# Triangle products laid out by half of the heads, with v2 in half its columns and Wo in two blocks

## The chip, the core and the metric

One core of a Trainium2 chip runs the whole program. The metric is device time in microseconds (us), median of several runs. The engines are TensorE (PE, with its weight loads PEld), VectorE (DVE), ScalarE (ACT), GpSimd (POOL) and SyncE (SP), which here issues all DMAs.

## What is computed

Four layers in a row on an image of (2, 64, 64, 256) values in fp32: a triangle attention layer, a global attention layer, a second triangle layer with other weights, and a 3x3 depthwise convolution. Only the two triangle layers are touched:

```python
q = (x_in @ Wq).reshape(B, N, N, H, d_k)      # k, v1, v2 alike; B, N, H, d_k = 2, 64, 8, 32
scores = jnp.einsum('bilhd,bljhd->biljh', q, k) / np.sqrt(d_k)
att = jax.nn.softmax(scores, axis=2)          # over l
out = jnp.einsum('biljh,bilhd,bljhd->bijhd', att, v1, v2)
attn_out = out.reshape(B, N, N, E) @ Wo
h = _layer_norm(x_in + attn_out, ln_agg_g, ln_agg_b)
mlp = jax.nn.relu(h @ W1 + b1) @ W2 + b2
return _layer_norm(mlp + h, ln_out_g, ln_out_b)
```

The sum over l of att[i,l,j,h] v1[i,l,c] v2[l,j,c] has three factors. It is formed as an elementwise product of att and v2 and then, for each channel c, a small matmul with v1.

## The kernel before

A triangle layer loops over the two images of the batch; each goes through two stages, so that there are four of each stage in the program.

**The v2 stage** (lines 318 to 455) has 16 groups of four values of l. TensorE transposes the inputs (L344), makes v2 (L351), q and k of the next group (L366) and the scores (L379, 64 small matmuls). ScalarE copies v2 out of PSUM in four copies of 64 partitions x 512 (L405): two for odd and even l, each to both halves of the partitions, so that v2[(half, l), channel, j] stands twice in SBUF, each time in full (256 channels x 64 j). Two of the four copies cross from one half of the partitions to the other.

**The pair stage** (from L460) has 32 pairs of rows i. A partition is (row of the pair, l). What a pair needs is cut into 16 units of 16 channels, `UNITS = "DDDPDPDPDPDDPDPD"`: D0 to D9 are multiplied by VectorE (L755, 5 heads), P0 to P5 by GpSimd (L836, 3 heads), each 128 x 1024 elements, from v2 and the attention. VectorE reads the attention from a PSUM bank, GpSimd from a copy in SBUF. Each engine has two product buffers, so a product k waits until TensorE has read product k - 2 (`product_free`). TensorE then does unit u of the pair as 16 matmuls (L581; fp32 matmuls are two instructions each, so a unit is 32): the weights are 32 columns of `v1_diag` for one channel, in which the 16 columns of the partition's row hold v1 on a diagonal and the others zero; they add up into one PSUM bank OW, [32 partitions for c % 4, column (c // 64, j)].

The order on each engine is written out by hand for each pair n, with three pairs in flight. TensorE: units 0 and 1 of n; Wo of n - 1 (L596, four matmuls of 128x256, one for each 64 channels, since the O block of one row is masked to its 16 of 32 partitions); units 2 to 5; W2 and the residual of n - 2 (L607, L610); units 6 to 8; transposes of x of n + 1 (L620); units 9 and 10; transposes of the attention of n + 1 (L629); unit 11; Wv1 of n + 1 (L636); transposes of hn of n - 1 (L642); units 12 to 15; W1 of n - 1 (L652). VectorE: D0 to D3, the residual add (L773, waits for Wo), D4, D5, reciprocal and probabilities (L779, L782), two sets of statistics (L788 to L799; the second waits for W2), D6, D7, five small operations for the inverse roots (L806 to L816), D8, D9. ScalarE: relu (L671), eight Exp (L678), Sqrt (L689), x (L693), hn (L697), two copies of the attention (L703, L704), the output (L709), hT (L715), v1 for low channels into `v1_diag` (`put_v1(0)`, L742, two copies), the eviction of OW in two copies with row masks as scales (L727), v1 for high channels (`put_v1(1)`). GpSimd: P0 to P5, then two operations on the output (L849, L851).

Unit 0 waits for the eviction of OW of the pair before (`o_copy`) and for `v1_low`; the first unit of GpSimd's, unit 3, waits for `v1_high`. `put_v1(0)` waits until the units with the channels below 128 of the pair before (up to unit 11) are done.

Of the kernel before, what the change touches and what calls it, by code (L numbers as in the profile page):

```python
# [27 lines left out]
P = 128  # L28
# [9 lines left out]
HD = 5  # L38
HPOOL = H - HD
CU = 16  # L40
REGIONS = E // 64
# [130 lines left out]
def triangle_layer(nc, consts, x, w, out, name):  # L172

    with ExitStack() as ctx:
# [9 lines left out]
        wv1, wo = sb("wv1", [P, KC, E]), sb("wo", [P, REGIONS, E])  # L184
# [3 lines left out]
        row_mask = sb("row_mask", [P, 2])  # L188

        v2 = sb("v2", [P, E, N])  # L190
# [29 lines left out]
        o_sb = part(REGIONS * P).rearrange("p (k i j) -> p k i j", k=REGIONS, i=2)  # L220
# [13 lines left out]
        weights_in, mask_made, b1_mm, b1_made, b_made = (sem(k) for k in ("weights_in", "mask_made", "b1_mm", "b1_made", "b_made"))  # L234
# [12 lines left out]
        with nc.Block() as block:  # L247
            @block.gpsimd
            def _(pool):
                credit_share(pool, s.values(), 0)  # L250

            @block.scalar
            def _(act):
                credit_share(act, s.values(), 1)

            @block.sync
            def _(sp):
                credit_share(sp, s.values(), 2)

            @block.vector  # L260
            def _(dve):
                credit_share(dve, s.values(), 3)
                for i in range(2):
                    ins = nc.vector.tensor_reduce(row_mask[:, i:i + 1],
                                                  eye.rearrange("p (g i q) -> p i g q", g=4, i=2)[:, i], AX_XY, ALU.add)
                ins.then_inc(mask_made, 1)
                dve.wait_ge(mask_made, 1)
# [3 lines left out]
        with nc.Fori(0, B) as b:  # L271
# [13 lines left out]
            with nc.Block() as block:  # L285
# [5 lines left out]
                def _(sp):  # L291
# [12 lines left out]
                    def load_weights(sp):  # L304

                        for dst, src in ((wv1, w["Wv1"]), (w1, w["W1"]), (w2, w["W2"])):
                            sp.dma_start(dst[:, :, :], src.rearrange("(k p) n -> p k n", p=P)).then_inc(weights_in, 16)
                        wo_rows = w["Wo"].rearrange("(k q g) n -> g q k n", k=REGIONS, g=4)
                        for g in range(4):
                            for i in range(2):  # L310
                                rows = slice(32 * g + 16 * i, 32 * g + 16 * i + 16)
                                sp.dma_start(wo[rows, :, :], wo_rows[g]).then_inc(weights_in, 16)
                        for dst, src in ((agg_g, w["ln_agg_g"]), (agg_b, w["ln_agg_b"]), (b1, w["b1"]), (b2, w["b2"])):
                            sp.dma_start(dst[:, :], src.rearrange("(k p) -> p k", p=P), allow_slow_non_contiguous=True).then_inc(weights_in, 16)
                        for dst, src in ((out_g, w["ln_out_g"]), (out_b, w["ln_out_b"])):
                            sp.dma_start(dst[:, :], src.rearrange("(a n) -> a n", a=1).to_broadcast([P, E])).then_inc(weights_in, 16)
# [71 lines left out]
                def _(act):  # L388
                    def body(g, where):
# [6 lines left out]
                        if where is not None:  # L396
                            i, u = where
                            act.wait_ge(s["v2_mm"], after(g))

                            for odd in range(2):  # L400
                                of = v2_psum[N * odd:N * odd + N, :, :]
                                for twice in range(2):
                                    rows = slice(N * twice, N * twice + N)
                                    to = v2[rows, :, bass.ds((i * 2 + u) * 4, 4)].rearrange("p n (a b) -> p b n a", b=2)[:, odd]
                                    ins = nc.scalar.activation(to, of.rearrange("p a n -> p n a"), ACT.Copy)  # L405
                            ins.then_inc(s["v2_copy"], 1)
# [58 lines left out]
            LOW = P  # L465
            LAST_LOW = ORDINAL["D"][LOW // CU - 1]
# [7 lines left out]
            def first_channel(u):  # L474

                e = UNITS[u]
                return (0 if e == "D" else HD * D) + ORDINAL[e].index(u) * CU
# [48 lines left out]
            with nc.Block() as block:  # L526
# [36 lines left out]
                def _(pe):  # L563
                    def unit(n, u):
# [11 lines left out]
                        if u == ORDINAL["P"][0]:  # L576
                            pe.wait_ge(s["v1_high"], after(n))
                        for at_ in range(CU):
                            c = first_channel(u) + at_
                            region, g = c // N, c % 4  # L580
                            mm = nc.tensor.matmul(psum[32 * g:32 * g + 32, OW, region * N:region * N + N],  # L581
                                                  v1_diag[:, c * 32:c * 32 + 32], src[:, at_ * N:at_ * N + N],
                                                  start=(u == 0 and at_ < 4), stop=(u == NU - 1 and at_ >= CU - 4),
                                                  skip_group_check=True)
                        mm.then_inc(s["unit_mm"], 1)

                    def body(n, prep, units, dense, last, i):
# [4 lines left out]
                        if dense:  # L592
                            pe.wait_ge(s["o_copy"], after(prv))
                            pe.wait_ge(s["hT_copy"], after(prv - 1))
                            for k in range(REGIONS):
                                mm = nc.tensor.matmul(psum[:, Y, 0:E], o_sb[:, k].rearrange("p i j -> p (i j)"), wo[:, k, :],  # L596
# [28 lines left out]
                        if prep:  # L625
                            pe.wait_ge(s["probs_ready"], after(nxt))
                            a_bank = psum[:, T, :].rearrange("p (t r j) -> p t r j", t=2, r=R)
                            for r in range(R):
                                mm = nc.tensor.transpose(a_bank[:, :, r, :], probs[:, r * P:r * P + P], eye)  # L629
# [34 lines left out]
                def _(act):  # L664
                    def body(n, prep, units, dense, last, i):
# [8 lines left out]
                        if prep:  # L674
                            act.wait_ge(s["a_copy"], after(nxt - 1))
                            for c in range(2 * R):
                                r, ii = divmod(c, 2)
# [40 lines left out]
                        if prep:  # L718
                            act.wait_ge(s["v1_mm"], after(nxt))
                            act.wait_ge(s["v1_diag_zero"], b + 1 + CREDIT)  # L720
                            act.wait_ge(s["unit_mm"], after(nxt - 1, NU, LAST_LOW + 1))
                            put_v1(0).then_inc(s["v1_low"], 1)
                        if units:
                            act.wait_ge(s["unit_mm"], after(n, NU))
                            act.wait_ge(s["wo_mm"], after(n - 1))
                            for ii in range(2):
                                ins = nc.scalar.activation(o_sb[:, :, ii, :],  # L727
                                                           psum[:, OW, 0:E].rearrange("p (k j) -> p k j", k=REGIONS),
                                                           ACT.Copy, scale=row_mask[:, ii:ii + 1])
                            ins.then_inc(s["o_copy"], 1)  # L730
# [4 lines left out]
                    def put_v1(upper):  # L735

                        for ii in range(2):
                            rows = slice(N * ii, N * ii + N)
                            first = v1_diag[rows, LOW * 32 * upper + 16 * ii:]
                            to = bass.AP(first.tensor, first.offset,  # L740
                                         [list(first.ap[0]), [64 * 32, 2], [4 * 32 + 1, 16], [32, 4]])
                            ins = nc.scalar.activation(to, psum[rows, V, E + LOW * upper:E + LOW * upper + LOW].rearrange(  # L742
                                "p (k q g) -> p k q g", k=2, g=4), ACT.Copy)
# [5 lines left out]
                def _(dve):  # L749
                    def unit(n, k):  # L750
                        c = k * CU
                        if k == 0:
# [3 lines left out]
                                                psum[:, A[n.slot], (c // D) * N:(c // D + 1) * N].unsqueeze(1).to_broadcast([P, CU, N]),  # L756
# [72 lines left out]
                def _(pool):  # L829
                    def unit(n, k):  # L830
                        c = HD * D + k * CU
                        h = c // D - HD
# [23 lines left out]
        clear(nc, [weights_in, mask_made, b1_mm, b1_made, b_made, *s.values()])  # L856
# [712 lines left out]
```

## Time and profile before

| | |
|---|---|
| median of 3 runs | 4985.59 us (4985.35 to 4988.38) |
| span of the profiled execution | 4988.1 us |
| TensorE matmul | 4651.0 us busy, 93% |
| TensorE weight loads | 3933.8 us, 79% |
| VectorE | 3491.5 us, 70% |
| ScalarE | 2487.4 us, 50% |
| GpSimd | 2173.7 us, 43% |
| L581, units' matmuls | 65536 instructions |
| L596, Wo | 1024 instructions, mean 392 ns from start to modelled end |

The profile is of one execution. Matmuls are pipelined: the next one starts before the modelled end of the one before, so what a matmul costs in a dense run is the distance between starts. Busy shares over the whole span mix stages with different limits; the timeline of one stage tells more. In a timeline, instructions of one kind that follow each other are merged, with their count behind an x, and the idle time before them and what ended it stand in brackets.

### The profile page before, as it was taken

How to read it: one execution, taken by the hardware profiler on the slowest of the kernel's cores; microseconds unless marked ns; L12 is line 12 of the kernel's file. 1: busy time of each engine (PE TensorE's matmuls, PEld its weight loads, DVE VectorE, ACT ScalarE, POOL GpSimd, SP SyncE). 2: the span in 40 equal slices, each digit the busy share in tenths (PEclk: the TensorE clock that was granted, in tenths of full speed). 3: DMA queues.
4: the chain of work that ended last, by engine and by line, in shares of the span. 5: the costliest groups of instructions: out<-in, count | busy, mean ns of one | idle time of the engine just before them, and what ended most of it. 6: DMA issues, size and time to landing. Idle time of an engine off the chain costs nothing. (4 is left out here: it accounts for less than half of the span.)

```text
span 4988.1 us, 212806 instructions
## 1 busy us (share of the span) xinstructions
PE 4651.0 (93%) x88656; PEld 3933.8 (79%) x88656; DVE 3491.5 (70%) x5701; ACT 2487.4 (50%) x6296; POOL 2173.7 (44%) x1145
## 2 busy tenths in 40 slices
PE   8899978999969999999899999998899978999967
PEld 7788867788846888888578888887788867888866
DVE  3788853888855666666656666663788853888866
ACT  4567645666623333333233333334567645666633
POOL 0799950899942000000310000000699950899930
PEclk9999989999979999999999999999999989999988
DMA  3000021000022000000210000003000022000012
GB/s 92 19 23 24 23 56 54 22 23 24 23 63 70 16 13 16 16 16 13 83 35 16 16 15 13 16 11 92 18 24 23 24 55 55 22 23 24 23 60 84
DMA packets 190095, 166.81 MB, mean 33 GB/s; under 512 B 26576, under 2 KB 184784, under 8 KB 189904
## 3 DMA queue, kind: packets, MB, share of 16 engines
q1 hardware_dynamic: 189904, 164.14, 11.0%
q8 instruction: 135, 2.21, 0.2%
q14 instruction: 56, 0.46, 0.0%
HBM read 113.74 MB, written 50.33 MB: 33 GB/s over the span
## 5 line engine op out<-in xcount | busy, mean ns | idle before, releaser
L836 POOL TENSOR_TENSOR tri_work<-tri_v,tri_work 128x1024 f32<-128x1024 f32 x768 | 1802.3, 2378 | 163.1 <-PE tri_psum L581 160.5
L755 DVE TENSOR_TENSOR tri_work<-tri_v,tri_psum 128x1024 f32<-128x1024 f32 x1280 | 1506.4, 1217 | 219.4 <-PE tri_psum L581 199.4
L581 PE MATMUL tri_psum<-tri_work 128*32 128x64 f32 x65536 | 1105.9, 221 | 41.2 <-issue 18.3
L581 PEld LDWEIGHTS tri_psum<-tri_work 128*32 128x32 f32 x65536 | 964.7, 110 | 199.4 <-issue 108.2
L1277 ACT ACTIVATE global_work<-global_psum 128x512 f32<-128x512 f32 x512 | 306.1, 598 | 995.8 <-PE global_psum L1236 995.8
L1255 PE MATMUL global_psum<-global_v_parts,global_pT_high 128*128 128x512 f32 x2048 | 767.5, 410 | 5.1 <-DVE global_pT_low L1336 4.6
L1355 POOL TENSOR_TENSOR global_work<-global_work,global_bp 128x256 f32<-128x256 f32 x64 | 45.9, 738 | 1569.6 <-DVE global_work L1312 1558.8
L1318 DVE TENSOR_REDUCE global_work<-global_work 128x1 f32<-128x512 f32 x512 | 349.4, 682 | 432.2 <-ACT global_work L1277 432.2
L1258 PE MATMUL global_psum<-global_v_parts,global_pT_low 128*128 128x256 f32 x2048 | 573.6, 280 | 0.0
L1255 PEld LDWEIGHTS global_psum<-global_v_parts,global_pT_high 128*128 128x128 f32 x2048 | 384.4, 188 | 97.1 <-DVE global_pT_low L1336 20.2
L1236 PE MATMUL global_psum<-global_k_high,global_q_high 128*128 128x512 f32 x1024 | 419.5, 410 | 15.3 <-DVE global_q_low L1295 12.6
L1236 PE MATMUL global_psum<-global_k_high,global_q_low 128*128 128x512 f32 x1024 | 406.1, 397 | 0.0
L1236 PE MATMUL global_psum<-global_k_low,global_q_high 128*128 128x512 f32 x1024 | 405.0, 396 | 0.0
L1258 PEld LDWEIGHTS global_psum<-global_v_parts,global_pT_low 128*128 128x128 f32 x2048 | 387.8, 189 | 2.8
L1336 DVE TENSOR_TENSOR global_pT_low<-global_psum,global_pT_high 128x512 fp32r<-128x512 f32 x512 | 354.0, 691 | 17.6
L169 DVE CAST global_pT_high<-global_psum 128x512 fp32r<-128x512 f32 x512 | 349.8, 683 | 23.0 <-PE global_psum L1246 23.0
L1283 ACT ACTIVATE global_work<-global_work 128x1024 f32<-128x1024 f32 x256 | 291.4, 1141 | 75.9 <-DVE global_work L1324 75.9
L689 ACT ACT_TABLE_LOAD x120 | 154.0, 1283 | 330.8 <-DVE tri_psum L799 330.7
L678 ACT ACTIVATE tri_psum<-tri_scores,tri_neg_max 128x64 f32 (+1 forms) x1024 | 307.1, 300 | 11.7 <-PEq L285 10.3
L1246 PE MATMUL global_psum<-eye,global_work 128*128 128x128 f32 x2048 | 306.3, 272 | 3.8 <-ACT global_work L1283 3.8
L1246 PEld LDWEIGHTS global_psum<-eye,global_work 128*128 128x128 f32 x2048 | 253.3, 140 | 65.3 <-ACT global_work L1283 4.6
L843 POOL MEMSET tri_work<- 128x8192 f32 x4 | 27.7, 6927 | 629.5 <-POOLq L285 629.5
(136 smaller groups left out, 7341.4 us busy)
## 6 DMA issues: line engine op xcount, KB each, us to landing
tri_work<-in_x SPq DMA_DIRECT2D x192, 128.0 KB, 2.1
tri_work<-x SPq DMA_DIRECT2D x192, 128.0 KB, 2.1
x<-tri_work SPq DMA_DIRECT2D x128, 128.0 KB, 1.7
tri_work<-in_x SPq DMA_DIRECT2D x128, 64.0 KB, 2.2
global_work<-x SPq DMA_DIRECT2D x16, 512.0 KB, 4.6
xn<-global_work SPq DMA_DIRECT2D x16, 512.0 KB, 4.9
qT<-global_work SPq DMA_DIRECT2D x32, 256.0 KB, 2.2
global_work<-qT SPq DMA_DIRECT2D x64, 128.0 KB, 2.2
```

Source lines behind the costliest of these rows:

```text
L169: return lib.tensor_copy(to, of)
L581: mm = nc.tensor.matmul(psum[32 * g:32 * g + 32, OW, region * N:region * N + N], v1_diag[:, c * 32:c * 32 + 32], src[:, at_ * N:at_ * N + ...
L678: ins = nc.scalar.activation(psum[:, T, c * N:c * N + N], scores_i[:, r, bass.ds((i + 1) * 2 + ii, 1), :].rearrange("p a l -> p (a l)"), A ...
L755: nc.vector.tensor_tensor(prod_d[k % 2].rearrange("p (d j) -> p d j", d=CU), v2[:, c:c + CU, :], psum[:, A[n.slot], (c // D) * N:(c // D + ...
L836: nc.gpsimd.tensor_tensor(prod_p[k % 2].rearrange("p (d j) -> p d j", d=CU), v2[:, c:c + CU, :], a_sb[n.slot][:, h * N:(h + 1) * N].unsque ...
L1236: mm = nc.tensor.matmul(psum[:, SB[c % 2], :], q_part[:, nxt.slot, k, :], k_part[:, k, keys], start=(k == 0 and at_ == 0), stop=(k == KC - ...
L1246: mm = nc.tensor.transpose(psum[:, TB[c % 2], t * P:t * P + P], rows[n.slot][:, c * BANK + t * P:c * BANK + (t + 1) * P], eye)
L1255: nc.tensor.matmul(psum[:, O[n.slot], :], pT_high[:, c % PT_SLOTS, t * P:t * P + P], v_parts[:, kt, :], start=(kt == 0), stop=False, skip_ ...
L1258: mm = nc.tensor.matmul(psum[:, O[n.slot], 0:E], pT_low[:, c % PT_SLOTS, t * P:t * P + P], v_high[:, kt, :], start=False, stop=(kt == KT - ...
L1277: nc.scalar.activation(rows[nxt.slot][:, c * BANK:(c + 1) * BANK], psum[:, SB[c % 2], :], ACT.Copy).then_inc(s["scores_copy"], 1)
L1318: nc.vector.tensor_reduce(maxima[:, c:c + 1], rows[nxt.slot][:, c * BANK:(c + 1) * BANK], AX_X, ALU.max).then_inc(s["chunk_max"], 1)
L1336: nc.vector.tensor_tensor(pT_low[:, c % PT_SLOTS, :], psum[:, TB[c % 2], :], pT_high[:, c % PT_SLOTS, :].bitcast(F32), ALU.subtract).then_ ...
```

## The change

A partition becomes (half of the heads, l) in place of (row of the pair, l). Channel c = 128 k + 64 h + m (k, h of 0, 1) belongs to half h. v2 holds 128 channels in each half of the partitions instead of 256, and its four copies are of 64 x 256. The 16 units of a pair are then 2 rows x 8 blocks of 16 local channels: D0 to D5 and P0, P1 are of the first row, D6 to D9 and P2 to P5 of the second. Their sizes, engines and order stay. The weights of a unit's matmul hold v1 of one row, for both halves, and the result has all 32 partitions used by both; its columns are (k, row, j). So the eviction of OW is one copy without masks, and Wo is two matmuls with 128 full rows. The masks and the two reductions that made them go. v1 is put into `v1_diag` by row instead of by channel: still two copies of 64 x 128 each time, of which one now crosses partition halves. `v1_low` then waits for the units up to 8, and `v1_high` is needed from unit 7 on.

```diff
-        wv1, wo = sb("wv1", [P, KC, E]), sb("wo", [P, REGIONS, E])
+        wv1, wo = sb("wv1", [P, KC, E]), sb("wo", [P, KC, E])
-        v2 = sb("v2", [P, E, N])
+        v2 = sb("v2", [P, CH, N])
...
-                        wo_rows = w["Wo"].rearrange("(k q g) n -> g q k n", k=REGIONS, g=4)
+                        wo_rows = w["Wo"].rearrange("(k h q g) n -> g h q k n", k=REGIONS, h=2, g=4)
...
-                                of = v2_psum[N * odd:N * odd + N, :, :]
-                                for twice in range(2):
-                                    rows = slice(N * twice, N * twice + N)
-                                    to = v2[rows, :, bass.ds((i * 2 + u) * 4, 4)].rearrange("p n (a b) -> p b n a", b=2)[:, odd]
-                                    ins = nc.scalar.activation(to, of.rearrange("p a n -> p n a"), ACT.Copy)
+                                of = v2_psum[N * odd:N * odd + N, :, :].rearrange("p a (k h m) -> p h k m a", h=2, m=64)
+                                for h in range(2):
+                                    rows = slice(N * h, N * h + N)
+                                    to = v2[rows, :, bass.ds((i * 2 + u) * 4, 4)].rearrange(
+                                        "p (k m) (a b) -> p b k m a", m=64, b=2)[:, odd]
+                                    ins = nc.scalar.activation(to, of[:, h], ACT.Copy)
...
+            D_CHANNELS = [(0, CU * k) for k in range(6)] + [(1, CU * k) for k in range(4)]
+            P_CHANNELS = [(0, 3 * D + CU * k) for k in range(2)] + [(1, 2 * D + CU * k) for k in range(4)]
+            HEADS = [(0, 0), (0, 1), (0, 2), (1, 0), (1, 1), (1, 2), (1, 3), (0, 3)]
...
-                        if u == ORDINAL["P"][0]:
+                        if u == FIRST_SECOND_ROW:
                             pe.wait_ge(s["v1_high"], after(n))
+                        row, first = channels_of(u)
                         for at_ in range(CU):
-                            c = first_channel(u) + at_
-                            region, g = c // N, c % 4
-                            mm = nc.tensor.matmul(psum[32 * g:32 * g + 32, OW, region * N:region * N + N],
-                                                  v1_diag[:, c * 32:c * 32 + 32], src[:, at_ * N:at_ * N + N],
+                            c = first + at_
+                            to, g = ((c // 64) * 2 + row) * N, c % 4
+                            at_diag = (row * CH + c) * 32
+                            mm = nc.tensor.matmul(psum[32 * g:32 * g + 32, OW, to:to + N],
+                                                  v1_diag[:, at_diag:at_diag + 32], src[:, at_ * N:at_ * N + N],
...
                             for k in range(REGIONS):
-                                mm = nc.tensor.matmul(psum[:, Y, 0:E], o_sb[:, k].rearrange("p i j -> p (i j)"), wo[:, k, :],
+                                mm = nc.tensor.matmul(psum[:, Y, 0:E], o_sb[:, k, :], wo[:, k, :],
...
-                            for r in range(R):
-                                mm = nc.tensor.transpose(a_bank[:, :, r, :], probs[:, r * P:r * P + P], eye)
+                            for row in range(2):
+                                for lo in range(2):
+                                    at_, other = HEADS.index((row, lo)), HEADS.index((row, 2 + lo))
+                                    block = (row * 2 + lo) * P
+                                    mm = nc.tensor.transpose(a_bank[:, at_:other + 1:other - at_, :],
+                                                             probs[:, block:block + P], eye)
...
-                                r, ii = divmod(c, 2)
+                                ii, r = c // 4, 2 * (c % 2) + c // 2 % 2
...
-                            for ii in range(2):
-                                ins = nc.scalar.activation(o_sb[:, :, ii, :],
-                                                           psum[:, OW, 0:E].rearrange("p (k j) -> p k j", k=REGIONS),
-                                                           ACT.Copy, scale=row_mask[:, ii:ii + 1])
-                            ins.then_inc(s["o_copy"], 1)
+                            nc.scalar.activation(o_sb, psum[:, OW, 0:E].rearrange("p (k n) -> p k n", k=REGIONS),
+                                                 ACT.Copy).then_inc(s["o_copy"], 1)
...
-                        for ii in range(2):
-                            rows = slice(N * ii, N * ii + N)
-                            first = v1_diag[rows, LOW * 32 * upper + 16 * ii:]
+                        of = psum[N * row:N * row + N, V, E:2 * E].rearrange("p (k h q g) -> p h k q g", h=2, q=16, g=4)
+                        for h in range(2):
+                            first = v1_diag[N * h:N * h + N, CH * 32 * row + 16 * h:]
```

`REGIONS` falls from 4 to 2 with it.

## Rows read from the trace of the kernel before

**Rows 1.** Busy time by engine (count of instructions) in the steady pairs.

```profile
core 0: us, PE busy (x) PEld busy (x) DVE busy (x) ACT busy (x) POOL busy (x), PEclk, DMA share, GB/s
...
249.45:631.65 382.20, 382.20 (x12882) 330.92 (x12881) 336.45 (x508) 264.52 (x828) 355.75 (x185) 1.00 0.08 24
```

**Rows 2.** Timeline of TensorE's matmuls in one steady pair.

```profile
start us, us, engine line op out<-in xcount [idle before <-releaser]
...
409.68 1.10 PE L581 MATMUL tri_psum<-tri_work 128*32 128x64 f32 x64
410.71 1.99 PE L596 MATMUL tri_psum<-tri_wo,tri_work 128*128 128x256 f32 x8
412.63 1.99 PE L581 MATMUL tri_psum<-tri_work 128*32 128x64 f32 x128
414.56 1.99 PE L607 MATMUL tri_psum<-tri_w,tri_work 128*128 128x256 f32 x8
416.39 0.61 PE L610 MATMUL tri_psum<-eye,tri_work 128*128 128x128 f32 x4
...
418.77 1.10 PE L581 MATMUL tri_psum<-tri_work 128*32 128x64 f32 x64
...
421.94 0.38 PE L642 MATMUL tri_psum<-eye,tri_work 128*128 128x128 f32 x2
422.25 2.13 PE L581 MATMUL tri_psum<-tri_work 128*32 128x64 f32 x128
...
426.29 0.42 PE L581 MATMUL tri_psum<-tri_work 128*32 128x64 f32 x15
```

**Rows 3.** Timeline of VectorE in the same pair: D2 and D3, add, D4 and D5, D6 and D7.

```profile
410.40 2.35 DVE L755 TENSOR_TENSOR tri_work<-tri_v,tri_psum 128x1024 f32<-128x1024 f32 x2 [1.25 <-PE tri_psum L581]
412.74 0.43 DVE L773 TENSOR_TENSOR tri_psum<-tri_psum,tri_work 128x256 f32<-128x256 f32 x1
413.35 2.35 DVE L755 TENSOR_TENSOR tri_work<-tri_v,tri_psum 128x1024 f32<-128x1024 f32 x2 [0.18 <-PE tri_psum L581]
...
417.72 2.35 DVE L755 TENSOR_TENSOR tri_work<-tri_v,tri_psum 128x1024 f32<-128x1024 f32 x2
```

**Rows 4.** Timeline of GpSimd in the same pair: P2 to P5.

```profile
413.84 9.38 POOL L836 TENSOR_TENSOR tri_work<-tri_v,tri_work 128x1024 f32<-128x1024 f32 x4 [1.07 <-PE tri_psum L581]
```

**Rows 5.** Timeline of ScalarE in the same pair: hn, v1, O, v1.

```profile
420.98 0.57 ACT L697 ACTIVATE tri_work<-tri_psum,tri_small 128x256 f32<-128x256 f32 x1 [1.26 <-DVE tri_small L816]
...
423.14 0.82 ACT L742 ACTIVATE tri_work<-tri_psum 64x128 f32<-64x128 f32 x2
424.44 0.84 ACT L727 ACTIVATE tri_work<-tri_psum,tri_row_mask 128x256 f32<-128x256 f32 x2 [0.49 <-PE tri_psum L581]
425.17 0.79 ACT L742 ACTIVATE tri_work<-tri_psum 64x128 f32<-64x128 f32 x2
```

**Rows 6.** Timeline in the first pair: D2 on VectorE, unit 2 on TensorE.

```profile
159.29 1.22 DVE L755 TENSOR_TENSOR tri_work<-tri_v,tri_psum 128x1024 f32<-128x1024 f32 x1 [0.20 <-PE tri_psum L581]
...
160.57 0.64 PE L581 MATMUL tri_psum<-tri_work 128*32 128x64 f32 x30 [0.77 <-DVE tri_work L755]
```

**Rows 7.** v2 stage: timeline of a steady and the last group; durations of L405.

```profile
81.38 3.62 PE L366 MATMUL tri_psum<-tri_work 128*128 128x256 f32 x16
81.69 2.46 ACT L405 ACTIVATE tri_v<-tri_psum 64x512 f32 x4 [1.71 <-PE tri_psum L351]
84.93 0.91 PE L379 MATMUL tri_psum<-tri_work 32*64 32x64 f32 x64
...
141.90 2.41 ACT L405 ACTIVATE tri_v<-tri_psum 64x512 f32<-64x512 f32 x4 [2.08 <-PE tri_psum L351]
144.45 1.28 PE L379 MATMUL tri_psum<-tri_work 32*64 32x64 f32 x64 [2.59 <-ACT tri_v L405]
...
L405 ACT ACTIVATE tri_v<-tri_psum x43: 600/606/619, 59.6 to 136.4; 64x512 f32 x39, 64x512 f32<-64x512 f32 x4
```

**Rows 8.** Timeline of TensorE at the end of the first pair stage.

```profile
693.43 1.89 PE L596 MATMUL tri_psum<-tri_wo,tri_work 128*128 128x256 f32 x8
```

## Prediction before the run

> **What bounds the kernel now.** I read the stages first, then one pair in the order of time on each engine, then the waits at the ends of the stages. The triangle layers run four stages of pair steps. In the middle of the first one TensorE's matmuls are busy all of 382.20 us at a granted clock of 1.00, GpSimd 355.75 us (93%), VectorE 336.45 us (88%), ScalarE 264.52 us (69%) [rows 1]. The pair repeats exactly: unit 0 starts at 409.68 and again at 426.29, a period of 16.61 us [rows 2]. The reader is to see that TensorE has no gap in between: units 0 and 1, Wo, units 2 to 5, W2 with the residual, units 6 to 8, and so on, each starting where the one before it ends. VectorE and GpSimd wait for TensorE: VectorE 1.25 us before its third product and 0.18 us before its fifth [rows 3], GpSimd 1.07 us before its third [rows 4]. So TensorE bounds the pair, but the other two have only 1.4 and 1.1 us to spare, and they are tied to it in both directions, since a product buffer is free when TensorE has read it. I write T for the start of unit 0, D0 to D9 and P0 to P5 for the products of VectorE and GpSimd, u0 to u15 for TensorE's units.
>
> **What the change removes and adds, part by part.** Products stay as they are: 16 units of 128x1024, 10 on VectorE and 6 on GpSimd, 16 matmuls each, in the same order on every engine. Only which (row, channel) a unit is changes.
>
> Wo: two matmuls of 128x256 instead of four. They are eight instructions now, from 410.71 to 412.63, 1.92 us or 0.24 us each [rows 2]; four go, so 0.96 us of TensorE's 16.61 us is taken off, on the path, in every pair. W2's run has eight of the same shape, from 414.56 to 416.39, 0.23 us each [rows 2], so the bounds are 0.92 and 0.96 us; I take Wo's own.
>
> Where that stall goes. With u2 ready to run 0.96 us earlier, what is late next? VectorE's D2 may not start before u0 has been read: it starts at T + 0.72, D3 ends at T + 3.07 [rows 2, 3]. None of this moves with Wo. Then VectorE runs through its fixed list (residual add, D4, D5, reciprocal, probabilities, two statistics, D6). Its only wait for what Wo held up is the 0.18 us before D4 [rows 3]; the rest is back to back, with pauses of its own that no TensorE work ends. Of that 0.18 us between none and all can go, since an instruction after the add also needs its own start; I take half, 0.09. Statistics 2 wait for W2's result, which ends with the residual at 416.39 + 0.61 = T + 7.32 now and, with u4 late by 0.18 (below), 0.78 us earlier after, so that they wait only for VectorE itself. So D6 starts at T + 8.04 - 0.09 = T + 7.95 and lasts 1.22 us [rows 3, 6]. TensorE starts on a product 0.055 us after its end (in the first pair D2 ends at 159.29 + 1.22 = 160.51, and u2 starts at 160.57 [rows 6]). So u10, which reads D6, starts no earlier than T + 9.23. On TensorE's side alone: u9 starts at 418.77 = T + 9.09 and u10 a unit later, at T + 9.57 (a unit is 0.48, a quarter of the 1.93 us from 412.63 to 414.56); after, that less 0.96, plus what u4 waits for D3. D3 ends at T + 3.07, so u4 starts at T + 3.13 at best, where TensorE could have at 412.63 + 2 x 0.48 - 0.96 = T + 2.95: 0.18. So T + 8.79. VectorE is later by 0.4 us, and sets the pair.
>
> From u10 to the next T nothing is taken off but one thing: the run u12 to u15 takes 2.13 us where an unhindered one takes 1.99 [rows 2]. That is u14 waiting for P5, which ends at 413.84 + 9.38 = 423.22 [rows 4]. After, u3 and with it P2 come 0.96 us earlier against T and u14 only 0.48, so this 0.13 us goes. Now u10 starts at 419.25 and T' is 426.29, 7.04 us; after, 6.91.
>
> Sum for a pair: 9.23 + 6.91 = 16.14 us, against 16.61: 0.47 to 0.48 saved, half of what Wo gives. With no part of the 0.18 us it is 0.39, with all of it 0.57.
>
> The other edits of a pair. ScalarE evicts O once instead of twice: 0.84 us becomes about 0.47. It ends at 425.28 and TensorE asks for it at 426.29 [rows 2, 5], so 1.0 us of slack hides it: nothing. If that cover were gone it would be a gain of 0.37 us. v1's second half is now asked for by unit 7 and not by unit 3; it is written by 425.17 + 0.79 = 425.96, before u0 of the pair starts [rows 2, 5]: nothing. v1's first half waits for unit 8 rather than 11, but it stands behind the product with Wv1, which follows unit 11 anyway: nothing. The hn transposes wait for ScalarE's hn, 420.98 + 0.57 = T + 11.87, 0.09 less after; TensorE comes there at T + 12.26 - 0.48 = T + 11.78 plus the handover, so this is just level and may cost 0.05 us. Exp in another order and the four transposes with another stride are the same instructions.
>
> The v2 stage. ScalarE's four copies shrink from 64x512 to 64x256. In the steady groups they end at 81.69 + 2.46 = 84.15 and the scores start at 84.93 behind 3.62 us of q and k products [rows 7]: hidden, nothing; uncovered it would be 0.8 us for each of 64 groups. In the last group nothing hides them: the scores wait 2.59 us and start 0.14 us after the copies' end [rows 7]. Copies of 64x128 take 0.40 us each [rows 5], of 64x512 0.60; for 64x256 I take 0.40 between them (bounds 0.40 and 0.50), 0.8 us saved for each of 4 stages. The masks' two reductions and half of Wo's bytes (8 DMAs as before) lie in the start of a layer beside the first loads; I cost them at nothing, at most 1 us for a layer.
>
> The end of a stage. The last Wo starts at once behind W1 and all that follows hangs on it [rows 8]: the whole 0.96 us.
>
> The sum: 31 pairs x 0.48 = 14.9, plus 0.96, plus 0.8, is 16.7 us for each of 4 stages, 67 us. The profiled execution has a span of 4988.1 us, 2.5 us over the median of 4985.59; 4988.1 - 67 = 4921 in its terms, and 4985.6 - 67 = 4919 for the median.
>
> **The rivals.** (1) All of Wo's time comes back. Then the pair would be bound by GpSimd's loop: P2 to P5 9.38, handover 0.05, u14 (423.28) to T' 3.01, T' to P2 4.16 - 0.96 = 3.20, in sum 15.64 us; TensorE alone would need 16.61 - 0.96 - 0.13 = 15.52. 0.97 x 31 + 1.8 is 32 us for each stage: 4858. For it: TensorE is busy all the time now. Against it: VectorE's list from D2 to D6 is 7.3 us that Wo does not hold up. Chance 0.08.
>
> (2) A smaller gain, 0.05 to 0.35 us for a pair: the hn wait, or a handover dearer than 0.055 us, as where a unit waits behind a transpose. With the ends of the stages 13 to 50 us: 4972 to 4935. Chance 0.13, more of it near the lower times.
>
> (3) No gain. TensorE would have room for Wo as it is, because its weight loads are busy only 330.92 of 382.20 us, 87%, below GpSimd's 93% [rows 1], and GpSimd would hold the pair at 16.61 us: 4985. Against it: the matmuls stand end to end, and the waits of both other engines end with a matmul in every pair [rows 3, 4]. Chance 0.04. The Trainium skill (Perfetto Trace Analysis, section Identifying the Most-Contended Engine) has this as a rule: matmul busy time tells little of how loaded TensorE is, the busy share of its weight loads more, and the engine with the highest share is the contended one.
>
> (4) Slower. v1's copies now cross halves of the partitions (row 0 from partitions 0 to 63 into both halves). Two of them must end before u0: now at 423.14 + 0.82 = 423.96, 2.33 us ahead of T' [rows 2, 5]. Each would have to take 1.2 us more than its 0.40 before that decides. If each took 2.0 us, ScalarE's 69% of 16.6 us, 11.5 us, would grow by 6.4 to 17.9 us, and the pair with it: 1.3 x 124 = +160 us, 5146. Against: v2's copies, of which half cross, last 600 to 619 ns alike [rows 7]. Chance 0.03.
>
> **How the numbers follow.** The forecast has 0.72, by 0.39 to 0.57 us for a pair: 4907 to 4930. The range reaches up into rival 2, to 4945, and down to 4885, halfway to rival 1, for handovers that are shorter than read; left out are rivals 1, 3 and 4 and the end of 2, under 0.2. A measurement of this kernel tells about 0.2%, 10 us, from no change. Faster by more: 0.72 + 0.08 + 0.12 = 0.92; within: 0.04 and the rest of 2, 0.05; slower 0.03.
>
> **What would show it.** In the profile after: a period of 16.14 us in the steady pairs; Wo's run x4 and about 1 us; the 0.18 us wait before D4 and GpSimd's 1.07 us largely gone; TensorE waiting about 0.2 us at u4 and 0.4 us at u10, both for VectorE's product; no wait at u14; the v2 stage at 7.5 us a group as before. It is wrong if the period is 15.7 or less (VectorE's list is shorter than read), if TensorE shows no wait for VectorE, if the granted clock of the steady stretch falls from 1.00, or if ScalarE's copies of v1 last over 1.2 us.

## The result and the profile after

The changed kernel takes 4881.6 us (median of 4 runs, 4876.8 to 4884.7) against 4986.5 us for the one before: ratio 0.9786, 95% interval 0.9774 to 0.9798, 105 us less. Run again later beside other kernels it took 4876.5 us, ratio 0.9779 (0.9766 to 0.9792). The forecast was 4919 us with a range of 4885 to 4945: right in sign, but the gain forecast (67 us) is 38 us too small, and 4881.6 lies below the range. The profiled execution has a span of 4878.2 us, 109.9 less than the 4988.1 of before.

Busy time in the steady pairs of the first pair stage, to set beside [rows 1] (columns as there):

```profile
core 0: us, PE busy (x) PEld busy (x) DVE busy (x) ACT busy (x) POOL busy (x), PEclk, DMA share, GB/s
246.30:624.56 378.26, 378.26 (x13346) 327.01 (x13345) 344.06 (x530) 268.01 (x840) 371.33 (x193) 1.00 0.08 25
```

GpSimd is now busy 98% of the time (93% before), VectorE 91% (88%); the granted clock is 1.00 as before. The timeline of TensorE's matmuls in one steady pair, to set beside [rows 2] (L587 is the unit, L602 Wo, L613 and L616 W2 and the residual, L653 the hn transposes, L663 W1):

```profile
start us, us, engine line op out<-in xcount [idle before <-releaser]
...
414.09 1.10 PE L587 MATMUL tri_psum<-tri_work 128*32 128x64 f32 x64
415.12 1.13 PE L602 MATMUL tri_psum<-tri_wo,tri_work 128*128 128x256 f32 x4
416.18 2.14 PE L587 MATMUL tri_psum<-tri_work 128*32 128x64 f32 x128
418.25 1.99 PE L613 MATMUL tri_psum<-tri_w,tri_work 128*128 128x256 f32 x8
420.08 0.61 PE L616 MATMUL tri_psum<-eye,tri_work 128*128 128x128 f32 x4
...
422.46 1.10 PE L587 MATMUL tri_psum<-tri_work 128*32 128x64 f32 x64
423.49 0.66 PE L639 MATMUL tri_psum<-eye,tri_work 128*128 128x128 f32 x4
...
425.94 1.99 PE L587 MATMUL tri_psum<-tri_work 128*32 128x64 f32 x128
...
429.85 0.77 PE L587 MATMUL tri_psum<-tri_work 128*32 128x64 f32 x40
```

T is again the start of unit 0, and T' that of the pair after. Unit 0 starts at T = 414.09 and at T' = 429.85: the period is 15.76 us, 0.85 less than before, where 16.14 was forecast. Wo takes 416.18 - 415.12 = 1.06 us where it took 1.92, so 0.86 is gone and not 0.96. Units 12 to 15 run in 1.99 us, without the wait at u14. The run of units 2 to 5 takes 2.14 where it took 1.99: from its start to the start of W2 it is 2.07 us against 1.93, so 0.14 us has come in, with a wait at u4. It is as long as what went at u14, where the run of units 12 to 15 took 2.06 us up to W1 before (422.25 to 424.31 in the trace of before) and takes 1.92 now. There is none at u10: units 9 and 10 take 1.03 us up to the transposes, as before. VectorE's timeline of the same pair, beside [rows 3]:

```profile
414.81 2.35 DVE L763 TENSOR_TENSOR tri_work<-tri_v,tri_psum 128x1024 f32<-128x1024 f32 x2 [1.11 <-PE tri_psum L587]
417.08 0.42 DVE L781 TENSOR_TENSOR tri_psum<-tri_psum,tri_work 128x256 f32<-128x256 f32 x1
417.41 2.34 DVE L763 TENSOR_TENSOR tri_work<-tri_v,tri_psum 128x1024 f32<-128x1024 f32 x2
419.67 0.19 DVE L787 RECIPROCAL tri_small<-tri_small 128x8 f32<-128x8 f32 x1
419.90 0.69 DVE L790 TENSOR_TENSOR tri_work<-tri_psum,tri_small 128x512 f32<-128x512 f32 x1
420.51 0.42 DVE L796 BATCH_NORM_STATS2 tri_small<-tri_psum 128x6 f32<-128x256 f32 x1
420.85 0.41 DVE L799 BATCH_NORM_STATS2 tri_small<-tri_psum 128x6 f32<-128x256 f32 x1
...
421.52 2.35 DVE L763 TENSOR_TENSOR tri_work<-tri_v,tri_psum 128x1024 f32<-128x1024 f32 x2
```

D2 starts at T + 0.72 as forecast, but D6 at T + 7.43 and not at T + 7.95. The list from D2 to D6 lasts 6.71 us; before, it lasted 417.72 - 410.40 = 7.32 [rows 3]. The reader is to see where the 0.61 us went: from D2 to the add 2.27 us instead of 2.34; from the add to D4 0.33 instead of 0.61; from D4 to D6 4.11 instead of 4.37, and 0.23 of these 0.26 us are at the second set of statistics. It starts 0.34 us after the first set now, while the first is still on record as running (0.42). In the profile before it came later:

```profile
416.46 0.42 DVE L788 BATCH_NORM_STATS2 tri_small<-tri_psum 128x6 f32<-128x256 f32 x1
417.03 0.43 DVE L791 BATCH_NORM_STATS2 tri_small<-tri_psum 128x6 f32<-128x256 f32 x1
```

That is 0.57 us after the first, a pause of 0.15 us with no releaser named beside it. But it starts 0.03 us after the end of W2's residual, 416.39 + 0.61 = 417.00 [rows 2]: it was a wait for TensorE, and in the table of waits of that stretch it is named in 10 of 18 pairs. GpSimd and ScalarE, beside [rows 4, 5]:

```profile
417.39 9.38 POOL L844 TENSOR_TENSOR tri_work<-tri_v,tri_work 128x1024 f32<-128x1024 f32 x4 [0.21 <-PE tri_psum L587]
```

```profile
409.01 0.56 ACT L708 ACTIVATE tri_work<-tri_psum,tri_small 128x256 f32<-128x256 f32 x1 [1.26 <-DVE tri_small L824]
...
411.17 0.83 ACT L750 ACTIVATE tri_work<-tri_psum 64x128 f32<-64x128 f32 x2
412.24 0.38 ACT L737 ACTIVATE tri_work<-tri_psum 128x256 f32<-128x256 f32 x1 [0.24 <-PE tri_psum L587]
412.65 0.82 ACT L750 ACTIVATE tri_work<-tri_psum 64x128 f32<-64x128 f32 x2
```

GpSimd's wait before P2 fell from 1.07 to 0.21 us. The waits of the kernel before, from 300 to 600 us, have one more row for the 18 pairs there, which the changed kernel has no longer: TensorE waits for GpSimd's product once in each pair, at u14.

```profile
PEld tri_psum L581 <- POOL tri_work L836: 3.0, 18, 0.2
```

The eviction of O takes 0.38 us and not 0.84; v1's copies, of which one in two now crosses the halves, take 0.83 and 0.82 us for two, as before.

In the v2 stage the last group's copies and the scores behind them, beside [rows 7]:

```profile
141.65 1.55 ACT L402 ACTIVATE tri_v<-tri_psum 64x256 f32<-64x256 f32 x4 [2.08 <-PE tri_psum L347]
...
143.34 0.90 PE L375 MATMUL tri_psum<-tri_work 32*64 32x64 f32 x64 [1.73 <-ACT tri_v L402]
```

Four copies take 1.55 us instead of 2.41, and the scores 0.90 us instead of 1.28, as the granted clock of their stretch is 1.00 (143.3 to 144.3) and was 0.50 before (144.4 to 145.8), the lower of the two levels. TensorE had been idle for 1.73 us ahead of them and for 2.59 us before the change.

Where the 110 us of the profiled executions are, summed over the four stages: 27 steady periods in each, 448.7 us before and 425.6 after, give 92 us. The first two and the last two periods of a stage, from Wo to Wo, give 1 us in sum. The v2 stages are 7 us shorter from their first to their last scores, of which 0.86 us each is the last group's wait for the copies; the rest is in the first groups, where TensorE waits for input DMAs, and differs from run to run. From the last scores to the first Wo it is 2 us, of which 0.38 us each is the scores' own time at the higher clock. The stretches ahead of the first scores give 6 us, and what follows the last Wo of all, with the convolution, 1 us.

### The profile page after: what moved, and what is told of

It is laid out like the page before. It is cut to its first block and busy times, and to the rows that moved or that the text cites. A ratio compares the mean times of both kernels' runs of the same rounds, so it can differ in the third digit from the quotient of the medians.

```text
span 4878.2 us, 211646 instructions
## 1 busy us (share of the span) xinstructions
PE 4541.5 (93%) x88144; PEld 3832.1 (79%) x88144; DVE 3454.6 (71%) x5697; ACT 2387.2 (49%) x6168; POOL 2174.4 (45%) x1145
## 5 line engine op out<-in xcount | busy, mean ns | idle before, releaser
L587 PE MATMUL tri_psum<-tri_work 128*32 128x64 f32 x65536 | 1111.7, 221 | 47.5 <-issue 27.3
L587 PEld LDWEIGHTS tri_psum<-tri_work 128*32 128x32 f32 x65536 | 968.6, 110 | 207.6 <-issue 81.3
```

Source lines behind the costliest of these rows:

```text
L587: mm = nc.tensor.matmul(psum[32 * g:32 * g + 32, OW, to:to + N], v1_diag[:, at_diag:at_diag + 32], src[:, at_ * N:at_ * N + N], start=(u = ...
```

## The experiments

The theory after the result, A: of the change only Wo's two matmuls count in a steady pair, and what then holds the pair is unit 0, D2 and D3 on VectorE, unit 4, and TensorE's own work behind it: D3 ends at 414.81 + 2.35 = T + 3.07 and TensorE takes it 0.055 us later, and from u4 on TensorE has no wait for the rest of the pair (15.76 - 3.13 = 12.63 us). The rivals: B, other edits have a part in the gain; C, TensorE's own work bounds the pair; D, GpSimd's loop does; and the theory of the prediction, in which D6 does. The periods below are from one start of Wo to the next in a steady pair.

**Wo alone.** The kernel before, with two of its four Wo matmuls:

```diff
-                            for k in range(REGIONS):
+                            for k in range(2):
                                 mm = nc.tensor.matmul(psum[:, Y, 0:E], o_sb[:, k].rearrange("p i j -> p (i j)"), wo[:, k, :],
-                                                      start=(k == 0), stop=(k == REGIONS - 1))
+                                                      start=(k == 0), stop=(k == 1))
```

> The kernel before with two of its four Wo matmuls for each pair and nothing else of the change (channels 128 to 255 are left out of the product with Wo). Theory A (of the whole change only the two Wo matmuls count in a steady pair, and the pair is then held by unit 0, D2, D3, unit 4 and TensorE's own work behind it): period 15.76 us as in the changed kernel, time 3 to 4 us above it, since the shorter v2 copies of the last group are missing: 4885 us. Theory B (ScalarE's single eviction of O, the later wait for v1's second half or the new layout give part of the gain): period above 15.9, time above 4900 us.

Measured 4885.9 us, ratio 0.9803 (0.9787 to 0.9819). Timeline of TensorE:

```profile
398.16 1.13 PE L596 MATMUL tri_psum<-tri_wo,tri_work 128*128 128x256 f32 x4
...
413.93 1.13 PE L596 MATMUL tri_psum<-tri_wo,tri_work 128*128 128x256 f32 x4
414.99 2.14 PE L581 MATMUL tri_psum<-tri_work 128*32 128x64 f32 x128
```

The period is 15.77 us, with the same 2.14 us for units 2 to 5. The four instructions that went are the whole gain of the steady pairs. That it is as large as TensorE's saving (0.86) is a coincidence: 0.14 us came back at u14 and 0.14 went at u4. B has nothing left there.

**Wo put back.** The changed kernel with its Wo done twice:

```diff
-                            for k in range(REGIONS):
+                            for k in (0, 1, 0, 1):
```

> The changed kernel with its two Wo matmuls done twice (the second time restarts the sum, so the result is the same). Theory A: the pair goes back to 16.6 us (TensorE's own 16.5 us, GpSimd's loop from P2 to P2 9.38 + 0.05 + 3.0 + 4.16 = 16.6), time 4978 to 4983 us. Theory B (other edits give part of the gain): below 4970 us.

Measured 4970.3 us, ratio 0.9970 (0.9959 to 0.9981). Timeline of TensorE:

```profile
405.35 1.99 PE L602 MATMUL tri_psum<-tri_wo,tri_work 128*128 128x256 f32 x8
...
421.97 1.99 PE L602 MATMUL tri_psum<-tri_wo,tri_work 128*128 128x256 f32 x8
```

The period is 16.62 us again. The time is 14 us below that of before and 8 below the expectation. None of that is in the steady pairs (27 periods last 448.6 us against 448.7). In the profiled execution 4.8 us are the last groups of the v2 stages, and 5.3 lie in the time from the first to the second group's scores, which varies. So B holds outside the steady pairs: 14 us here, and 6 to 9 us as the difference between the 98.9 us that two Wo matmuls alone gained and the 104.8 and 107.6 us of the whole change (the intervals of these ratios overlap). The 4.8 us of the v2 copies are accounted for; the rest is not tied to an edit.

**One Wo matmul less.**

```diff
-                            for k in range(REGIONS):
+                            for k in range(1):
                                 mm = nc.tensor.matmul(psum[:, Y, 0:E], o_sb[:, k, :], wo[:, k, :],
-                                                      start=(k == 0), stop=(k == REGIONS - 1))
+                                                      start=True, stop=True)
```

> The changed kernel with one Wo matmul instead of two (local channels 64 to 127 of each half are left out of the product with Wo). Another 0.48 us of TensorE's work is gone in every pair. Theory A (VectorE's D3, tied to unit 0, releases unit 4 at T + 3.13 us, whatever stands before it): the steady period stays 15.76 us; only the ends of the stages gain, 4 x 0.5 to 1 us: 4878 us. Theory C (TensorE's own work bounds the pair): 0.48 x 124 = 60 us less, 4822 us.

Measured 4870.6 us, ratio 0.9776 (0.9759 to 0.9792), where the changed kernel has 0.9786 and 0.9779. Timeline of TensorE:

```profile
409.33 0.70 PE L602 MATMUL tri_psum<-tri_wo,tri_work 128*128 128x256 f32 x2
410.29 2.23 PE L587 MATMUL tri_psum<-tri_work 128*32 128x64 f32 x128 [0.27 <-DVE tri_work L763]
...
425.09 0.70 PE L602 MATMUL tri_psum<-tri_wo,tri_work 128*128 128x256 f32 x2
```

The period stays at 15.76 us. The reader is to see that the next units did not come earlier by the half that was taken off: u2 waits for D2, and the run of units 2 to 5 is 2.23 us long, since u4 waits for D3. C falls: in the changed kernel TensorE is busy in the whole stretch by the profile's measure (378.26 of 378.26 us), and still its own work doesn't bound the pair. As u2 and with it u3 come 0.1 us earlier here, GpSimd's loop (below) has 0.1 us of slack, so it is VectorE's loop that holds 15.76. The median is 7 us below the expectation; the period has no part in that, and the first groups of this execution's v2 stages are 6 us shorter than the changed kernel's.

**O evicted twice.**

```diff
+                            nc.scalar.activation(o_twice, psum[:, OW, 0:E].rearrange("p (k n) -> p k n", k=REGIONS),
+                                                 ACT.Copy)
                             nc.scalar.activation(o_sb, psum[:, OW, 0:E].rearrange("p (k n) -> p k n", k=REGIONS),
```

> The changed kernel with ScalarE's eviction of O done twice, the first time into a tile that nobody reads: two copies as before the change. Theory A: the eviction is needed only by the next unit 0, about 1 us later, so no change, 4881 us within 5. Theory B: it is on the path, 0.4 us for each pair, about +50 us.

Measured 4871.3 us, ratio 0.9774 (0.9758 to 0.9790); period 15.76 us, as theory A has it; the median is 10 us below the 4881 expected, where 5 were allowed, with the same period. ScalarE's two evictions take 0.66 us, and nothing waits for them:

```profile
410.85 0.38 ACT L738 ACTIVATE tri_work<-tri_psum 128x256 f32<-128x256 f32 x1 [0.23 <-PE tri_psum L588]
411.13 0.38 ACT L740 ACTIVATE tri_work<-tri_psum 128x256 f32<-128x256 f32 x1
```

**A longer list on VectorE between D2 and D6.**

```diff
                         if dense:
                             dve.wait_ge(s["h0_ready"], after(prv))
+                            nc.vector.bn_stats(small[:, 72:78], h0)
                             nc.vector.bn_stats(stats1, h0).then_inc(s["stats1"], 1)
```

> The changed kernel with one more statistics operation on VectorE (a second bn_stats of the same 128x256 tile into unused columns), between the probabilities and D6: 0.34 us more in VectorE's list from D2 to D6. Theory A: D6 is ready 0.13 us before TensorE comes to unit 10, so 0.2 us of the 0.34 show: period 15.97, about +25 us, 4906 us. The theory of the prediction (D6 holds the pair already): +0.34 x 124 = +42 us, 4924 us. Theory C (TensorE alone bounds): no change.

Measured 4899.1 us, ratio 0.9828 (0.9812 to 0.9845), 7 us below theory A's 4906 and 25 below the 4924 of the prediction's theory. Timeline of TensorE:

```profile
400.67 1.13 PE L602 MATMUL tri_psum<-tri_wo,tri_work 128*128 128x256 f32 x4
...
408.01 1.33 PE L587 MATMUL tri_psum<-tri_work 128*32 128x64 f32 x64
409.27 0.66 PE L639 MATMUL tri_psum<-eye,tri_work 128*128 128x128 f32 x4
...
416.66 1.13 PE L602 MATMUL tri_psum<-tri_wo,tri_work 128*128 128x256 f32 x4
```

The period is 15.99 us, 0.23 more, and now units 9 and 10 take 1.26 us up to the transposes instead of 1.03: the wait that the prediction had put there appears when VectorE's list is 0.34 us longer. In the changed kernel D6 has about 0.1 us of slack. Its chain is the right one and was taken too long.

**More product buffers.** The room that v2 gave up allows five buffers for VectorE (10 products a pair, so that a buffer belongs to the same unit in every pair) and three for GpSimd (6 products):

```diff
-                units = ORDINAL[engine]
-                if k >= 2:
-                    return after(n, NU, units[k - 2] + 1)
-                return after(n - 1, NU, units[len(units) + k - 2] + 1)
+                units, depth = ORDINAL[engine], DEPTH[engine]
+                if k >= depth:
+                    return after(n, NU, units[k - depth] + 1)
+                return after(n - 1, NU, units[len(units) + k - depth] + 1)
...
-        prod_d = [part(CU * N) for _ in range(2)]
+        prod_d = [part(CU * N) for _ in range(5)]
```

Five for VectorE alone:

> The changed kernel with five product buffers for VectorE instead of two, in the room that v2 gave up: D2 and D3 no longer wait for units 0 and 1 of their pair. Theory A: the wait of unit 4 for D3 goes, and the pair falls to GpSimd's loop, 9.38 + 0.05 + 3.0 + 3.2 = 15.62 us, 0.14 less: 4864 us. Theory C (unit 4 does not count, TensorE's work does): no change, 4881 us.

Measured 4871.8 us, ratio 0.9766 (0.9750 to 0.9782). TensorE and GpSimd:

```profile
407.14 2.13 PE L589 MATMUL tri_psum<-tri_work 128*32 128x64 f32 x128
...
411.18 1.10 PE L589 MATMUL tri_psum<-tri_work 128*32 128x64 f32 x64
412.21 1.13 PE L604 MATMUL tri_psum<-tri_wo,tri_work 128*128 128x256 f32 x4
413.27 1.99 PE L589 MATMUL tri_psum<-tri_work 128*32 128x64 f32 x128
```

```profile
398.73 9.39 POOL L846 TENSOR_TENSOR tri_work<-tri_v,tri_work 128x1024 f32<-128x1024 f32 x4 [0.21 <-PE tri_psum L589]
...
414.49 2.37 POOL L846 TENSOR_TENSOR tri_work<-tri_v,tri_work 128x1024 f32<-128x1024 f32 x1 [0.21 <-PE tri_psum L589]
```

The wait for D3 is gone (units 2 to 5 run in 1.99 us), but the period is 15.75 us: u14 waits for P5 again (2.13 us for units 12 to 15). GpSimd's loop runs from the start of P2 over P5, u14, the next T' and u3 to the next P2, since P2 needs the buffer that u3 reads. It is 9.39 + 0.05 + 3.01 (u14 to T') + 3.31 (T' to P2, 411.18 to 414.49) = 15.76, not the 15.62 expected, as Wo's run saved 0.86 and not 0.96. So in the changed kernel two loops tie, VectorE's through u0 and u4 and GpSimd's through u3 and u14, both at 15.76. The median, 4871.8 us, is 8 us above the 4864 expected: this expectation was wrong by the mis-sized Wo.

Three for GpSimd alone, five and three together, and the changed kernel itself, side by side:

> As with five buffers for VectorE, and three instead of two for GpSimd, so that P2 no longer waits for unit 3. Theory A: TensorE's own work is left, 15.76 less the 0.2 us that it still waits: period 15.55, close to GpSimd's own 15.5 us: 4856 us. If GpSimd's own work holds the pair instead, 15.5 to 15.6 as well; if the waits only move to another place, 15.76 and 4881 us.

> The changed kernel as it is, beside the two that follow, on the same chip: period 15.76 us, 4875 to 4882 us. Every theory expects this.

> The changed kernel with three product buffers for GpSimd instead of two and VectorE's two as they are. Theory A (D3 releases unit 4): period 15.76 us, no change. Theory D (since VectorE's five buffers alone did not shorten the period, GpSimd's loop through unit 3 is the bound in the changed kernel already): period 15.69 as with both, 9 us less.

> Five buffers for VectorE and three for GpSimd, as before, now beside the changed kernel itself: period 15.69 us, TensorE's own work with no wait in it; with 0.07 us for each of 124 pairs and about 2 us at the start of each stage, where VectorE runs ahead of TensorE, 10 to 18 us less than the changed kernel: 4860 to 4870 us.

With three for GpSimd alone the time is 4872.3 us, ratio 0.9779 (0.9765 to 0.9792), beside 4876.5 us, 0.9779 (0.9766 to 0.9792), of the changed kernel: no change. The period is 15.76 us, and the wait at u4 is still there:

```profile
395.16 1.13 PE L604 MATMUL tri_psum<-tri_wo,tri_work 128*128 128x256 f32 x4
396.22 2.14 PE L589 MATMUL tri_psum<-tri_work 128*32 128x64 f32 x128
...
410.92 1.13 PE L604 MATMUL tri_psum<-tri_wo,tri_work 128*128 128x256 f32 x4
```

With both it is 4859.3 us, ratio 0.9741 (0.9725 to 0.9757), and 4858.9 us, 0.9738 (0.9725 to 0.9751), the second time: 18 us less than the changed kernel on the same chip. Timeline of TensorE with both:

```profile
410.56 1.13 PE L604 MATMUL tri_psum<-tri_wo,tri_work 128*128 128x256 f32 x4
411.62 1.99 PE L589 MATMUL tri_psum<-tri_work 128*32 128x64 f32 x128
...
421.24 1.99 PE L589 MATMUL tri_psum<-tri_work 128*32 128x64 f32 x128
...
426.18 1.13 PE L604 MATMUL tri_psum<-tri_wo,tri_work 128*128 128x256 f32 x4
```

The period is 15.62 us, and both runs of four units take 1.99 us: no unit waits for a product, and this is TensorE's own work. Either loop alone holds 15.76, and each hides what the other's removal would give. The 15.55 expected for the first run took 0.2 us off for TensorE's waits, which are worth 0.14. The 15.69 expected for the second was taken from starts of VectorE's reciprocal that don't repeat evenly; from Wo to Wo it is 15.62. This kernel is faster than both kernels of the change.

## Why the prediction was right and wrong, step by step

- *TensorE bounds the pair before, the other two have 1.4 and 1.1 us to spare*: half right. Wo's matmuls were on the path, as the kernel before with two of them shows. But TensorE's own work is 15.62 us with all buffers, and 0.86 more with the longer Wo is 16.48, not 16.61. The last 0.14 us was u14's wait for P5, which stands in the waits of each of 18 pairs. With P2 waiting for u3 and u14 for P5, GpSimd's loop, 9.38 + 0.05 + 3.01 + 4.16 = 16.60 us, was the period. Its 1.07 us of idle time at P2 lay inside this loop and was no slack. (The kernel before was not run with more buffers, so this rests on the sums.)
- *Wo's four instructions are worth 0.96 us*: mis-sized, 0.86. The run of eight lasted 1.92 us to the next unit, the run of four 1.06. In both, the first instruction takes 0.32 us to the next start and the last 0.31, and those between 0.21 to 0.22. The four that went are of those between; a mean over the run (0.24) spreads the two dear ones over all. The lower bound, 0.92 from W2's mean, had the same flaw.
- *What is late next is VectorE's fixed list from D2 to D6, 0.4 us behind TensorE at u10*: **this is the step that failed.** D2 starts at T + 0.72 as said, but the list lasts 6.71 us and not 7.23. "With pauses of its own that no TensorE work ends" was wrong: the 0.15 us before the second statistics was a wait for W2, which the prediction named a sentence later and put at nothing. It was worth 0.23 us, with the overlap that two long instructions of VectorE otherwise have; before D4 0.28 us went and not 0.09, and before the add 0.07. The bound for the time before D4, 0 to 0.18, was too narrow, as it left the overlap out. D6 then comes 0.1 us before TensorE; the longer list shows that the chain itself is real.
- *u4 waits 0.18 us for D3*: right in place. The run of units 2 to 5 is 0.14 us longer (with the 0.10 us by which Wo is dearer, 0.08 was due), but the prediction took it as covered by the wait at u10. It is one of the two loops that hold the pair. One Wo matmul less moved nothing.
- *P5's wait at u14 goes*: right, 2.13 us became 1.99. GpSimd's loop, which rival 1 had at 15.64 us, is 15.76.
- *The sum of 0.48 us for a pair, in 31 pairs*: 0.85 in the steady ones. 27 periods of each stage had it, 92 us in sum where the forecast counts 52. The other four of each stage gave 1 us in sum where it counts 8, and everything outside them 17 us where it counts 7. The last two misses nearly cancel, which is luck.
- *The eviction of O, v1's order, Exp and transposes at nothing*: right, shown for the eviction; for the others by the kernel before with two Wo matmuls, whose period is that of the changed one. The wait for hn that might cost 0.05 us did not come: hn is done at 409.57, 11.24 us after the start of its pair, and TensorE comes to its transposes at T + 11.54.
- *v2 stage 0.8 us*: the copies gave 0.86 us, and the scores 0.38 more at the higher clock level. Steady groups unchanged, as said. The stretches ahead of the first scores, costed at nothing to 1 us for a layer, gained 6 us in sum. The smaller load of Wo is not shown as the cause: the kernel before with two Wo matmuls loads all of Wo and gained 7 us there.
- *Rival 1 (all of Wo's time)* at 4858 us is where the kernel comes only with more buffers, 4859. *Rivals 2 and 3* fell. The rule behind rival 3 is that of the Trainium skill (Perfetto Trace Analysis, section Identifying the Most-Contended Engine). The trace does not bear out what it would have meant here: weight loads were busy 87% against GpSimd's 93%, and leaving out four instructions of TensorE for each pair gave 99 us alone. GpSimd did hold the period, but through a loop in which Wo's time stood. *Rival 4*: v1's crossing copies take 0.41 us each.

The range was built on bounds for each term, but the terms of VectorE's list were not opened for it; its lower end, 4885, was set halfway to rival 1 and worked out from no row.

## What to carry to other kernels

When a kernel repeats with one period, every engine is locked to the bound one, and a pause of 0.15 us between two instructions of another engine can be a wait whatever the table names: compare each start with the ends on the bound engine (0.03 us here), and compare pauses with the overlap that the same engine shows elsewhere. After taking work from the bound engine, write down every loop through every other engine, since several may be equally long, as the two of 15.76 us here, and then only removing all of them shows a gain. Idle time of an engine inside such a loop is no slack. Cost a shortened run by its dear first and last instruction and its steps, not by its mean.

## What the runs showed that was not expected

- In a dense sequence VectorE starts an instruction 0.08 us before the recorded end of the one before (0.34 us from the first to the second statistics, which last 0.42 each), where it waits for nothing. Behind short ones, as the reciprocal of 128x8, there is a pause of 0.03 to 0.06 us instead.
- From the first to the second group's scores of a v2 stage it took 7.6 to 13.1 us in the profiled executions of the kernels here, where a steady group takes 7.5 to 7.6. In the first stage of the changed kernel TensorE waits 2.89 us for an input DMA there, with one Wo matmul less 0.95. Summed over the four stages, this time was 33 us in an execution of 4866 us (one Wo matmul less), 36 in one of 4871 (three buffers for GpSimd), 39 in ones of 4877 and 4880 (the changed kernel) and 41 in one of 4882 (O evicted twice), all with a period of 15.76 us. This is why periods tell more here than times.
